# The last shared-expert chunk is computed behind the routed tiles instead of ahead of them

## The diff under test

The eighth chunk's ups, gelus and downs move behind the last routed tile and the transposes of the combine weights. Its ups use PSUM banks 0 and 1 in turn, each waiting for the gelu two before it, and its downs bank 2. VectorE adds its shared sum just before that chunk's routed sum. `after(eng, s, n, most)` is a wait on semaphore s for n, left out where n is not positive.

```diff
-    PRE = 8
+    PRE = 7
...
-            return (6, 0, 1, 2, 3, 6, 0, 1)[n] if c == 0 else (n + 2) % 4
+            if c == 0:
+                return (6, 0, 1, 2, 3, 6, 0, 1)[n]
+            return (n + 2) % 4 if c < PRE else n % 2
...
-                if c > 0:
+                if c >= PRE:
+                    after(pe, f1_sb, c * SH * FB + n - 1, 10 ** 6)
+                elif c > 0:
                     pe.wait_ge(f1_sb, c * SH * FB + n - 3)
...
-                bank = 4 + c % 2 if c else 6
+                bank = 2 if c >= PRE else 4 + c % 2 if c else 6
...
-                if s == 0 and c > 2:
+                if s == 0 and 2 < c < PRE:
                     pe.wait_ge(shared_sb, c - 1)
...
+            for n in range(SH * FB):
+                up(NCH - 1, n)
+            pe.wait_ge(cbt_sb, 1)
+            for s in range(CB):
+                down(NCH - 1, s)
+
             pe.wait_ge(b2_in, 16 * 2 * CB)
...
+            for n in range(SH * FB):
+                gelu(NCH - 1, n)
             for c in range(NCH):
                 act.wait_ge(back_in[c], 32)
...
-                v.scalar_tensor_tensor(seqs, ps[0:S, 4 + c % 2 if c else 6, 0:CB * C], 1.0 / SH, seqs,
+                v.scalar_tensor_tensor(seqs, ps[0:S, 2 if c >= PRE else 4 + c % 2 if c else 6, 0:CB * C],
+                                       1.0 / SH, seqs,
                                        ALU.mult, ALU.add).then_inc(shared_sb, 1)
...
-            dve.wait_ge(shared_sb, NCH)
+            dve.wait_ge(shared_sb, PRE)
             for c in range(NCH):
+                if c == NCH - 1:
+                    add_shared(c)
+                    dve.wait_ge(shared_sb, NCH)
                 dve.wait_ge(back_in[c], 32)
```

## The program it belongs to

```python
def _mlp(x, w1, b1, w2, b2):                     # 128 -> 512 -> 128
    return jax.nn.gelu(x @ w1 + b1, approximate=False) @ w2 + b2
gate_probs = jax.nn.softmax(x @ gate_w.T, axis=-1)
top_v, top_i = jax.lax.top_k(gate_probs, 4)      # of 16 experts
top_v = jax.nn.softmax(top_v, axis=-1)
combine = einsum('tk,tke->te', top_v, one_hot(top_i))
routed = sum(combine[:, e:e+1] * _mlp(x, re_w1[e], re_b1[e], re_w2[e], re_b2[e]) for e in range(16))
shared = sum(_mlp(x, se_w1[j], se_b1[j], se_w2[j], se_b2[j]) for j in range(2)) / 2
return routed + shared                           # and the residual h is added
```

## The kernel as it stood

| stretch, us | what runs | TensorE busy, us | granted clock | DMA share |
|---|---|---|---|---|
| 300 to 340 | shared chunks | 39.97 of 40 | 0.93, then 1.00 | 0.17, then 0.21 |
| 360 to 600 | routed tiles | 233.98 of 240 | 1.00 | 0.23 |
| 640 to 660 | end of the tiles, start of the gather | 11.09 of 20 | 0.61 | 0.72 |
| 660 to 690 | sums and stores | 25.80 of 30 | 0.98 | 0.89 |

### Its profile

How to read it: one execution, slowest core, us unless ns; L and a number is a source line. 1 busy time by engine, 2 the same in 40 slices (tenths; PEclk the granted TensorE clock), 3 DMA queues, 4 the chain that set the end, 5 groups by cost and what they waited for, 6 DMA issues and landing times.

```text
span 690.6 us, 17965 instructions
## 1 busy us (share of the span) xinstructions
PE 618.7 (90%) x4936; PEld 506.7 (73%) x4937; DVE 332.4 (48%) x1195; ACT 415.0 (60%) x1242; POOL 337.3 (49%) x404
## 2 busy tenths in 40 slices
PE   3769999999998799969989999999999999999497
PEld 1446677777775577656789999999999999899242
DVE  1536768878885425350034444444444444444243
ACT  2749999999996543425335555555555555555254
POOL 1069600237777778875024444444444444444354
PEclk9659999999999999999999999999999999999689
DMA  8990000001111112311202222222222222211697
GB/s 169 330 270 3 2 1 3 16 21 49 46 49 49 45 49 60 83 45 41 55 20 65 65 63 63 62 61 64 65 62 61 62 62 64 61 52 32 150 248 193
DMA packets 53721, 51.10 MB, mean 74 GB/s; under 512 B 11136, under 2 KB 43233, under 8 KB 53617
## 3 DMA queue, kind: packets, MB, share of 16 engines
q1 hardware_dynamic: 42874, 33.20, 19.4%
q0 software_dynamic: 10496, 16.95, 8.4%
q10 hardware_dynamic: 279, 0.07, 0.1%
HBM read 31.28 MB, written 21.00 MB: 76 GB/s over the span
## 4 chain that ended last, share of the span: by engine, by line
PE 65%; ACT 19%; issue 6%; DMA 5%; SPq 2%; DVE 2%; POOL 0%; ACTq 0%; DVEq 0%
PE ps L787 21%; PE ps L776 18%; ACT w_flat L871 9%; PE ps L604 8%; PE ps L591 8%; DMA w_all<-results 3%; PE ps L767 2%; DMA w_flat<-xT 2%; SPq L425 2%; ACT q_t L903 2%; ACT w_flat L879 2%; ACT o_t L910 1%; ACT xt_all L926 1%; ACT xlnt L919 1%; ACT hg_t L901 1%
## 5 line engine op out<-in xcount | busy, mean ns | idle before, releaser
L953 ACT ACTIVATE hg_t<-ps,w_flat 128x128 f32<-128x128 f32 x544 | 155.5, 369 | 142.4 <-PE ps L776 139.0
L495 POOL DMA_INDIRECT results<-pad_v,xg x136 | 134.9, 992 | 184.8 <-DVE pad_v L1297 182.2
L787 PE MATMUL ps<-w_all,hg_t 128*128 x1088 | 154.1, 285 | 9.6 <-issue 5.8
L470 POOL DMA_INDIRECT ordered<-store,slot_u x128 | 134.3, 1049 | 37.7 <-issue 34.6
L787 PEld LDWEIGHTS ps<-w_all,hg_t 128*128 128x128 f32 x1088 | 131.7, 191 | 25.2 <-issue 22.8
L776 PE MATMUL ps<-w_flat 128*128 128x128 f32 x1088 | 144.2, 276 | 0.8 <-DVE w_flat L1290 0.8
L776 PEld LDWEIGHTS ps<-w_flat 128*128 128x128 f32 x1088 | 132.2, 192 | 1.4 <-DVE w_flat L1290 1.0
L871 ACT ACTIVATE w_flat<-ps,top_s,krec 121x121 f32<-121x121 f32 x256 | 96.0, 486 | 0.3 <-DVE top_s L1127 0.3
L1279 DVE COPY w_flat<-w_all 128x516 f32 x136 | 60.2, 443 | 72.6 <-issue 72.6
L1297 DVE COPY pad_v<-ps 128x128 f32<-128x128 f32 x136 | 39.7, 292 | 92.9 <-PE ps L787 92.6
L604 PE MATMUL ps<-w_sb,act_t 128*121 128x128 f32 x512 | 61.9, 283 | 6.9 <-DVE y_all L1214 5.6
(11 more groups left out here) (175 smaller groups left out, 801.4 us busy)
## 6 DMA issues: line engine op xcount, KB each, us to landing
xg<-ordered SPq DMA_DIRECT2D x136, 64.5 KB
w_all<-results SPq DMA_DIRECT2D x8, 896.0 KB
w_all<-re_w SPq DMA_DIRECT2D x4, 1024.0 KB, 8.6
w_all<-re_w SPq DMA_DIRECT2D x16, 256.0 KB, 7.3
results<-pad_v,xg POOLq DMA_INDIRECT x136
ordered<-store,slot_u POOLq DMA_INDIRECT x128
y<-y_all SPq DMA_DIRECT2D x8, 224.0 KB
w_flat<-xT SPq DMA_DIRECT2D x6, 187.5 KB
```

What stands on the lines that cost most here:

```text
L470: pool.indirect_dma_start(ordered, bass.IndirectOffsetOnAxis(ap=slot_u[:, k, b:b + 1], axis=0), x2_rows[:, b, :], None).then_inc(sorted_in ...
L495: pool.indirect_dma_start(results, bass.IndirectOffsetOnAxis(ap=xg_ids[:, t % U, C:C + 1], axis=0), yg[:, t % R, :], None).then_inc(yg_out ...
L787: mm = nc.tensor.matmul(ps[:, 4 + r % 2, 0:C], hg_t[:, r % 4, fb, :], w_all[:, e, at:at + C], start=(fb == 0), stop=(fb == FB - 1))
L953: g = nc.scalar.activation(hg_t[:, q % 4, fb, :], ps[:, 2 + q % 2, fb * TS:(fb + 1) * TS], ACT.Gelu, bias=w_t[:, q % 4, F + fb:F + fb + 1])
```

## Forecast, written ahead of the run

The prediction took TensorE to bound the kernel where the change acts first: 13.6 us gained ahead of the routed tiles less 3.6 us showing in the tail, net 10.0 us, giving 683.4 us, range 679.5 to 688.0 us.

## Measured

Change in run time: -1.7%.

The changed kernel takes 681.54 us (679.75 to 684.08, four runs) against 693.5 us before (four runs): the ratio is 0.9829, with a 95% interval of 0.9801 to 0.9857. The predicted time was 683.4 us. The profiled execution took 681.37 us with a span of 679.5 us; before the span is 690.6 us.

The account below looks back on a forecast made before the run.

Parts of the forecast that it names:

- the whole 13.64 us are gained ahead of the tiles: Ahead of the first routed tile: without the last shared chunk's 6.50 us ups and 7.14 us downs, tiles start 13.6 us earlier.
- the gelus start about 5 us after the last tile's copy: In the tail: gelus can start at 647.99 us, eight at about 0.9 us apiece, until about 655.5 us.
- the clock comes back during the downs: In the tail: downs behind the gelus estimated at 7.5 us, between 6.2 us at full clock and 12.4 us at half.
- the feared way to 699 us: In the tail: half clock through all downs and three chunks of sums, costing some 6 and 10 us more; about 699 us.
- the time at which TensorE is free for the sums: In the tail: the downs end and the sums can start at 663 us on the earlier profile's clock.
- the sums follow at 3.44 us each: End of the tail: eight chunks' sums take 27.5 us and end at about 690.5 us, against 686.9 us before.
- VectorE's extra addition: In the tail: adding the moved chunk's shared sum fits within a 3.44 us period of the sums.
- about 3.6 us of it shows: In the tail: idle time before the first sums hides most of the moved work; about 3.6 us lengthens the kernel.
- the longer tail was a slower gather: Rival on the tail: moved work is hidden whole; without the chunk, still 681.5 us and a 50.9 us tail. No chance given.
- ScalarE sets the price by a later scaling, or VectorE by its addition: Rival on the tail: eight gelus delay scaling, VectorE adds once more; with four downs, still 681.5 us. No chance given.
- the clock is a large part of the gain: Rival on the tail: moved work restores full clock before the sums; with the chunk twice, 691 to 693.5 us. No chance given.

## Review

### Why the prediction was right, and which term it mis-sized

The main cause of the gain: 13.6 us of TensorE work, the eighth chunk of the shared experts, were taken from a place where TensorE was never idle and nothing else held up the next stage, and put into a tail where TensorE had been waiting for gathered rows. The kernel went from 693.5 to 681.54 us by it. Two measurements size the place ahead of the tiles. Computing the chunk there as well as in the tail takes 695.7 us, against 682.13 us for the changed kernel on the same chip: 13.6 us. Leaving the chunk out altogether takes 680.68 us, against 693.91 us for the kernel before: 13.2 us. What the chunk costs in the tail is the small rest: 695.7 against 693.91 us (ratio 1.0022, interval 1.0002 to 1.0042), or 682.13 against 680.68 us, 1.5 to 1.8 us by the medians. These differences are uncertain by about 1 us: leaving out 28 of the 32 downs in the tail alone took 2.6 us off the changed kernel (679.58 us).

Step by step:

- That the whole 13.64 us are gained ahead of the tiles held. The first tile's transpose moved from 349.4 to 335.7 us, and it follows the seventh chunk's downs without an idle row, so its rows and banks were ready there; its first up then waits 0.76 us for a copy, in both profiles. The exact 13.7 us of this pair are in part chance, as a second profile of the changed kernel has that start at 337.7 us; the timed runs above size the place at 13.2 to 13.6 us.
- That the gelus start about 5 us after the last tile's copy (its result leaving PSUM) and take until 12.5 us after it was close: 5.6 us and 13.2 us. The first gelu waited 1.06 us for its up, which ran at the half clock.
- That the clock comes back during the downs was wrong in its place: it came back during the ups. The granted clock was 0.50 at 632 to 633 us, 0.83 at 635 to 636 us and 1.00 from then on, and all the downs took 7.29 us, as they had ahead of the tiles. So the feared way to 699 us, the half clock through all downs and three chunks of sums, did not open. (Its sum was also off: against the 7.5 us that the prediction had for the downs, the half clock adds 4.9 us and not 6 us, so that way led to about 698 us.) The estimate for the time at which TensorE is free for the sums was still good, 20.0 us after the last copy against 19.5 us measured, but partly by luck: the gelus ended 0.7 us later than estimated, and the 28 downs behind them took 6.3 us instead of 7.5 us.
- That the sums follow at 3.44 us each and end the kernel held: eight of them without an idle row, and no transfer in the chain of the tail, where before the gather's transfers had 39.4% and their issue 25.3%. VectorE's extra addition, expected to fit in, took 0.68 us, and VectorE still waited 0.97 us for the last sums.
- That "about 3.6 us of it shows", of the moved work, is the term that was mis-sized. It compared the new tail with the one profiled tail before, 47.62 us from the last tile's copy to the end of the span, in which the last gathered rows came 38.3 us after the last tile's copy. That gather was the quickest of six profiles; the others had 39.2 to 41.9 us. Three profiles with the whole moved work have tails of 50.59, 50.87 and 50.95 us, a mean of 50.8 us; the one before and those without the work, or with four of its downs, have 47.62, 48.95 and 48.39 us, a mean of 48.3 us. A price of 1.5 to 2.6 us, by these medians and means, in the place of 3.6 us makes the gain 11.0 to 12.1 us, where 10.0 us were predicted and 12.0 us measured. The timed runs don't fix the price closer: the intervals of the changed kernel (0.9792 to 0.9852 of the time before) and of the one without the chunk (0.9782 to 0.9841) overlap. In the first measurement the interval of the changed kernel's ratio, 0.9801 to 0.9857, allows a gain of 9.9 to 13.8 us, so the 10.0 us lie at its edge. But the interval of the kernel with the chunk twice allows 0.1 to 2.9 us over the kernel before, which leaves the 3.6 us out. That the kernel before usually has a later gather than in its one profile is likely from the five others, and not shown.

The rivals. That the longer tail was a slower gather falls: with the chunk computed twice the last rows came 2.6 us later than in the changed kernel beside it, and the tail was only 0.4 us longer; the start of the sums sets it. The chains of waits say the same: in all three profiles with the whole chunk in the tail no transfer stands in the tail's chain, and in the three others the gather's transfers have 39.4 to 40.6% of it. That ScalarE sets the price by a later scaling, or VectorE by its addition, falls: with all gelus and the addition kept and 28 of 32 downs left out, the sums started 14.0 us after the last copy instead of 19.2 us, TensorE waited for rows again, and the kernel took 679.58 us, no more than without the chunk.

That the clock is a large part of the gain falls too. Moved work does bring the full level back ahead of the sums: their first six matmuls take 2.74 us, and 4.86 us where the chunk is left out and TensorE waits 7.02 us for rows ahead of them. But the kernel with the chunk in both places had the full clock there and was no faster than the one before; where the first sums run slowly, later ones wait up to 1.02 us for rows anyway and the loss is taken up. The kernel with four of the downs in the tail has its first sums at 2.74 us and waits for rows too; it took 1.1 us less than the one without the chunk, which the intervals don't separate, so an effect of the clock of up to about that size isn't excluded. The Trainium skill, in "TensorE: Matmul & The Clock Gate" under "Loop structure matters more than you think", tells of matmuls that run cold behind a long wait for a DMA. The trace agrees that the sums behind the wait run slowly, with 4.86 against 2.74 us; but the granted clock of that run had fallen ahead of the wait already, to 0.58 at 629 to 630 us, where the wait ends at 638.70 us. The chain of that tail ends in the gather, so these microseconds were off the path that sets the end.

### What to carry to other kernels

Work on a busy engine was worth its whole length here, as the next stage waited for nothing else, and the price at the new place was the part by which it exceeded the slack there. Count that slack from the end back: the eight sums take 27.5 us, so the moved work costs nothing as long as TensorE gets to the sums 27.5 us ahead of the earliest end that the last gathered rows allow. Where that end hangs on transfers, take their time from more than one profile before a difference of 2 us is put into a sum: here a single tail made the price 3.6 us instead of 1.5 to 2.6 us.

### What was not expected of the hardware

- The same gather took 38.3, 39.2, 39.4, 39.4, 41.2 and 41.9 us from the last tile's copy to the last chunk's scaling, in six profiles with the same transfers. It isn't ordered by how much work runs beside it: the two runs of the changed kernel have 41.2 and 39.4 us. In five of the profiles the first piece of the gather is issued 2.9 us after the last copy, in the one with the latest rows after 4.0 us. Why the rest varies was not tried and stays open.
- The granted clock fell within the transposes at the end of the tiles, from 0.97 at 631 to 632 us to 0.50 in the next microsecond, with TensorE busy for 0.40, 0.43 and 0.53 of the three microseconds ahead of the fall and no idle row above 0.69 us behind the last tile. It rose again at 635 to 636 us, while the ups ran without an idle row, the first of them at the half clock.
